# A post-norm decoder layer: x loaded feature-major, ten weight chunks as plain fp32, all remainders on VectorE, the last residual on TensorE

**Trace summary.** The page is one execution under the profiler, slowest core; times in us unless marked ns, Lnnn a source line. Parts: engine busy times, 40 slices in busy tenths (PEclk is TensorE's granted clock), DMA queues, the critical chain, the costliest instruction groups (busy, mean ns, idle before and its releaser), DMA issues.

```text
span 122.8 us, 1472 instructions; the slowest of 8 cores (116.1 to 122.8 us)
## 1 busy us (share of the span) xinstructions
PE 95.6 (78%) x507; PEld 71.8 (58%) x507; DVE 94.2 (77%) x127; ACT 66.9 (55%) x113; POOL 55.0 (45%) x36
## 2 busy tenths in 40 slices
PE   6489988999659822999946999999506999999800
PEld 6386756776337502687724787789405767865500
DVE  0024968899669998999999999997997579788160
ACT  4044749584198994019980799968026468320020
POOL 1000000069203699912569382999970089900010
PEclk9999999999999995589999999999975599999997
DMA  2989999999999999997970997940000000000004
GB/s 54 248 266 312 314 350 340 352 331 328 328 350 354 348 344 330 287 307 268 292 250 25 256 290 295 418 196 0 0 0 0 0 0 0 5 0 0 0 4 146
DMA packets 7446, 24.52 MB, mean 200 GB/s; under 512 B 976, under 2 KB 1456, under 8 KB 7440
## 3 DMA queue, kind: packets, MB, share of 16 engines
q1 hardware_dynamic: 7168, 24.14, 60.5%
q10 hardware_dynamic: 272, 0.30, 0.9%
HBM read 23.97 MB, written 0.46 MB: 199 GB/s over the span
## 4 chain that ended last, share of the span: by engine, by line
DVE 21%; DMA 20%; PE 19%; issue 15%; POOL 13%; ACT 7%; POOLq 0%; DVEq 0%; ACTq 0%
DMA w_raw<-w_all 15%; PE bank L298 6%; POOL w_raw L1046 6%; DVE ln L850 5%; DMA ident<-identity 5%; ACT w_hi L592 4%; DVE k_mix L772 4%; DVE w_lo L751 3%; POOL w_lo L1027 3%; PE bank L308 2%; PE bank L490 2%; PE bank L315 2%; DVE prob L796 2%; POOL b_lo L1027 2%; PE bank L375 2%
## 5 line engine op out<-in xcount | busy, mean ns | idle before, releaser
L1027 POOL TENSOR_TENSOR w_lo<-w_raw,w_hi 128x1024 fp32r<-128x1024 f32 x14 | 37.4, 2684 | 52.5 <-ACT w_hi L592 52.5
L592 ACT ACTIVATE w_hi<-w_raw 128x1024 fp32r<-128x1024 f32 x40 | 41.6, 1055 | 13.4 <-DMA w_raw<-w_all 10.2
L751 DVE TENSOR_TENSOR w_lo<-w_raw,w_hi 128x1024 fp32r<-128x1024 f32 x26 | 33.2, 1297 | 5.6 <-ACT w_hi L592 5.5
L298 PE MATMUL bank<-w_hi,xz_hi 128*112 128x512 f32 x48 | 20.5, 427 | 3.3 <-ACT w_hi L592 3.3
L298 PE MATMUL bank<-w_hi,xz_lo 128*112 128x512 f32 x48 | 19.9, 414 | 0.0
L308 PE MATMUL bank<-w_lo,xz_hi 128*112 128x512 f32 x48 | 15.2, 419 | 0.5 <-POOL w_lo L1027 0.3
L298 PEld LDWEIGHTS bank<-w_hi,xz_hi 128*112 128x112 f32 x48 | 9.0, 187 | 7.8 <-issue 5.3
L298 PEld LDWEIGHTS bank<-w_hi,xz_lo 128*112 128x112 f32 x48 | 9.0, 187 | 2.5
L610 ACT ACTIVATE prob<-prob,shift 112x112 f32<-112x112 f32 x16 | 6.0, 377 | 6.9 <-DVE shift L789 6.9
L308 PEld LDWEIGHTS bank<-w_lo,xz_hi 128*112 128x112 f32 x48 | 7.8, 180 | 3.0 <-POOL w_lo L1027 1.1
L751 DVE TENSOR_TENSOR xz_lo<-bank,xz_hi 128x448 fp32r<-128x448 f32 x4 | 2.5, 620 | 7.5 <-ACT xz_hi L592 7.5
(11 more groups left out here) (120 smaller groups left out, 188.2 us busy)
## 6 DMA issues: line engine op xcount, KB each, us to landing
w_raw<-w_all SPq DMA_DIRECT2D x40, 512.0 KB, 14.5
ct<-ctx_tok SPq DMA_DIRECT2D x3, 512.0 KB, 19.5
b_raw<-lora_b_bias SPq DMA_DIRECT2D x1, 512.0 KB, 8.0
x_in_sb<-x_tok SPq DMA_DIRECT2D x1, 448.0 KB, 5.5
a_raw<-lora_a SPq DMA_DIRECT2D x1, 256.0 KB, 7.5
out<-y SPq DMA_DIRECT2D x2, 112.0 KB, 2.5
out<-y ACTq DMA_DIRECT2D x1, 224.0 KB, 2.5
tables<-rotary_causal SPq DMA_DIRECT2D x1, 112.0 KB, 14.7
```

What stands on the lines that cost most here:

```text
L298: pe.matmul(ACC[g][0:S, :], a[:, k, :], w_hi[c % RING][:, kk, :], start=(k == 0 and a is hi), stop=False)
L592: return act.activation(to, frm, ACT.Copy)
L751: return dve.tensor_tensor(to, a, b.bitcast(F32), ALU.subtract)
L1027: return pool.tensor_tensor(to, a, b.bitcast(F32), ALU.subtract)
```

**Timings so far.**

| | before |
|---|---|
| median of 3 runs | 123.11 us (122.35 to 123.33) |
| profiled execution, slowest core (2) | span 122.8 us |
| spans of the 8 cores | 116.1 to 122.8 us |
| PE busy | 95.6 us, 78% |
| VectorE (DVE) busy | 94.2 us, 77% |
| ScalarE (ACT) busy | 66.9 us, 55% |
| GpSimd (POOL) busy | 55.0 us, 45% |
| DMA | 24.52 MB |
| GpSimd remainders `w_lo` x14 | 37.4 us, 2684 ns each |
| VectorE remainders `w_lo` x26 | 33.2 us, 1297 ns each |

**Reference program.**

```python
# x (8, 112, 1024), ctx (8, 375, 1024), all fp32
q, k, v = x @ Wq, x @ Wk, x @ Wv             # 16 heads of 64; q and k get a rotary embedding
attn = softmax(where(causal, q @ k.T, -1e9) / 8)
x = layernorm(x + (attn @ v) @ Wo)
x = layernorm(x + softmax(x @ ctx.T) @ ctx)  # cross-attention without projections
y = x @ W.T + bias + (x @ A[i].T) @ B[i].T   # i by batch element; rank 16, off for some elements
x = layernorm(x + y)
```

**Change tried.** x is also loaded feature-major (`x_t`), which takes the place of the eight transposes at the start; the token-major x is loaded later. Chunks 0, 1, 2, 3, 6, 9, 12, 15, 18 and 21 (of q, k and v) are multiplied as plain fp32, x_t by the raw weights, two matmuls for a chunk and no splitting. All remainders that are left are on VectorE: of its own 26 weight remainders and GpSimd's 14, 30 stay, and the two of ct and the two of the low-rank factors (`rest_ct`, `rest_low`) come over. GpSimd keeps three memsets and the three powers of the norms. The last residual is a plain fp32 matmul of the identity by each half of z2 (`add_residual`). The order of VectorE's and ScalarE's work changes with it; `round_b` and both `rest_low` now stand in the feed-forward stage.

```diff
-HI_V = []
-REST_V = [0, 1, 2, 3, 4, 5, 6, 7, 8, 10, 12, 13, 14, 15, 17, 23, 27, 28, 29, 31, 34, 35, 36, 37, 38, 39]
-REST_P = [9, 11, 16, 18, 19, 20, 21, 22, 24, 25, 26, 30, 33, 32]
-
-
-def diagonal(c):
-
-    n, first = divmod(c - F0, CK)
-    tiles = [KK * first + kk for kk in range(KK)]
-    return [(k % KK, (k - GROUP * n) * P) for k in tiles if k // GROUP == n]
-
-
-def build(nc, x_tok, w_all, ctx_tok, lora_a, lora_b_bias, starts, route, rotary_causal, identity, out):
+NATIVE = (0, 1, 2, 3, 6, 9, 12, 15, 18, 21)
+SPLIT = [c for c in range(CHUNKS) if c not in NATIVE]
+DONE = [0, 1, 2, 4, 6, 5, 8, 9, 10, 12, 13, 14, 16, 18, 17, 20, 21, 22, 24, 25, 26, 28, 29, 30]
+
+
+def build(nc, x_tok, x_feat, w_all, ctx_tok, lora_a, lora_b_bias, starts, route, rotary_causal, identity, out):
     st = ExitStack()
     with st:
...
-            sp.dma_start(x_in_sb[:, :], x_tok).then_inc(x_in, 16)
-            load_w(*range(0, 9))
+            sp.dma_start(x_t[:, fours(0), :], x_feat[:, fours(0), :]).then_inc(x_t_in[0], 16)
+            load_w(0)
+            sp.dma_start(x_t[:, fours(1), :], x_feat[:, fours(1), :]).then_inc(x_t_in[1], 16)
+            load_w(*range(1, 9))
             sp.dma_start(tables[:, :, :], rotary_causal).then_inc(tables_in, 16)
             load_w(*range(9, 20))
             load_ct(0)
...
             load_ct(1)
             load_w(*range(23, 26))
             load_ct(2)
+            sp.dma_start(x_in_sb[:, :], x_tok).then_inc(x_in, 16)
             load_w(*range(26, 36))
...
+            def native(c):
+
+                g, ck = divmod(c, CK)
+                if ck == 0 and g >= CK:
+                    pe.wait_ge(qk_kept, g - CK + 1)
+                pe.wait_ge(x_t_in[KK * ck // GROUP], 16)
+                wait_raw(pe, c)
+                for kk in range(KK):
+                    k = KK * ck + kk
+                    last = pe.matmul(ACC[g][0:S, :], x_t[:, k, :], w_raw[c % RING][:, kk, :],
+                                     start=(k == 0), stop=(k == KT - 1))
                 last.then_inc(acc_done if ck == CK - 1 else chunk_done, 1)
...
             pe.wait_ge(warm_set, 1)
-            warm_up(WARM_UP[0])
-            pe.wait_ge(ident_in, 16)
-            pe.wait_ge(x_in, 16)
-            for n in range(2):
-                turn_tiles(X_TURN[n], x_in_sb, range(GROUP * n, GROUP * n + GROUP), x_turned)
-            warm_up(WARM_UP[1])
-
-            high(0)
-            high(1)
-            low(0)
-            low(1)
-            high(2)
-            low(2)
-            high(3)
-            low(3)
+            for _ in range(WARM_UP):
+                pe.matmul(WARM[:, :], warm[:, 0:P], warm[:, :], start=True, stop=True)
+
+            native(0)
+            native(1)
+            native(2)
+            native(3)
             high(4)
             high(5)
             low(4)
+            native(6)
             low(5)
-            high(6)
             high(7)
-            low(6)
             low(7)
             high(8)
+            pe.wait_ge(ident_in, 16)
             turn_qk(0)
             low(8)
             turn_qk(1)
-            high(9)
+            native(9)
             score(0)
-            low(9)
             high(10)
+            high(11)
             low(10)
-            high(11)
             low(11)
-            high(12)
+            native(12)
             high(13)
-            low(12)
             high(14)
             low(13)
-            high(15)
             turn_prob(0)
             low(14)
-            low(15)
+            native(15)
             high(16)
             turn_qk(2)
             high(17)
             turn_qk(3)
             low(16)
-            high(18)
+            native(18)
             score(1)
             low(17)
...
+            native(21)
             head_out(0)
...
-            low(21)
             low(22)
             low(23)
...
-                return pe.matmul(ACC[8 + n][0:S, :], a[:, k, :], w[c % RING][:, kk, :],
-                                 start=(k == 0 and a is hz_hi and w is w_hi), stop=(n == 1 and k == KT - 1 and w is w_lo))
+                return pe.matmul(ACC[8 + n][0:S, :], a[:, k, :], w[c % RING][:, kk, :], start=False, stop=(n == 1 and k == KT - 1 and w is w_lo))
+
+            def add_residual(n):
+
+                pe.wait_ge(z_set, 3 + n)
+                pe.wait_ge(cp_rest, 2)
+                pe.matmul(ACC[8 + n][0:S, :], ident[0:S, 0:S], z2[:, half(n)], start=True, stop=False)
...
+            add_residual(0)
             for k in range(GROUP):
                 pe.wait_ge(z_rounded, 3 + k // KK)
                 ffn(0, k, hz_hi, w_hi)
             turn_z(3, z2)
+            add_residual(1)
...
             def round_x(n):
-                act.wait_ge(x_turned, n + 1)
-                copy(xz_hi[:, fours(n), :], four(X_TURN[n])).then_inc(x_rounded, 1)
+                act.wait_ge(x_t_in[n], 16)
+                copy(xz_hi[:, fours(n), :], x_t[:, fours(n), :]).then_inc(x_rounded, 1)
...
             act.wait_ge(warm_set, 1)
             act.activation(table[:, :], warm[:, 0:1], ACT.Exp)
             round_x(0)
-            round_w(0, 1)
             round_x(1)
-            round_w(2, 3, 4, 5)
+            round_w(4, 5)
             keep_qk(0)
-            round_w(6, 7, 8)
+            round_w(7, 8)
             keep_qk(1)
-            round_w(9, 10, 11, 12, 13)
+            round_w(10, 11, 13)
             exponentials(0)
-            round_w(14, 15, 16)
+            round_w(14, 16)
             keep_qk(2)
             round_w(17)
             keep_qk(3)
-            round_w(18, 19)
+            round_w(19)
             keep_prob_t(0)
             exponentials(1)
-            round_w(20, 21)
+            round_w(20)
             exponentials(2)
             round_w(22)
             keep_v(0)
...
             round_z(0, xz_hi)
             round_ct(1)
             round_ct(2)
-            round_w(34, 33)
+            round_w(32, 33)
+            round_z(1, xz_hi)
             round_a()
-            round_z(1, xz_hi)
-            round_b()
             set_x1(0)
             cross_exp(0)
             round_cp(0)
...
             cross_exp(1)
             part_weights()
             round_cp(2)
-            round_w(32, 35)
+            round_w(34, 35)
             round_z2(0)
             round_z2(1)
-            round_w(37)
+            round_w(36)
             round_z(3, hz_hi)
-            round_w(36, 38, 39)
+            round_b()
+            round_w(37, 38, 39)
             act.wait_ge(back_set, 2)
             act.activation(y[:, half(0)], ACC[stage("f0")][0:S, :], ACT.Identity, bias=ln[2][:, 4:5],
                            scale=ln[2][:, 3:4]).then_inc(y_ready_a, 1)
...
                                          op0=ALU.mult, op1=ALU.mult).then_inc(back_set, 1)
 
             def add_attention(n):
+                dve.wait_ge(x_in, 16)
                 dve.wait_ge(acc_done, stage("o0") + n + 1)
                 dve.tensor_tensor(z1[:, half(n)], ACC[stage("o0") + n][0:S, :], x_in_sb[:, half(n)],
                                   ALU.add).then_inc(z_set, 1)
 
             def rest_x(n):
                 dve.wait_ge(x_rounded, n + 1)
-                subtract(xz_lo[:, fours(n), :], four(X_TURN[n]), xz_hi[:, fours(n), :]).then_inc(x_rest, 1)
+                subtract(xz_lo[:, fours(n), :], x_t[:, fours(n), :], xz_hi[:, fours(n), :]).then_inc(x_rest, 1)
 
             def rest_ct(c):
                 dve.wait_ge(ct_rounded, c + 1)
                 dve.wait_ge(ct_turned, 2 * c + 2)
                 subtract(ct_lo[c][:, :], ct[c][:, :], ct_hi[c][:, :]).then_inc(ct_rest_v, 1)
+
+            def rest_low(which):
+                dve.wait_ge(low_rounded, which + 1)
+                lo, raw, hi = ((a_lo[:, :, :], a_raw[:, :, :], a_hi[:, :, :]),
+                               (b_lo[0:RB, :], b_raw[0:RB, :], b_hi[0:RB, :]))[which]
+                subtract(lo, raw, hi).then_inc(low_rest, 1)
 
             def cross_top(p):
 
...
 
             dve.memset(warm[:, :], 1.0).then_inc(warm_set, 1)
             rest_x(0)
-            rest_w(0, 1)
             rest_x(1)
-            rest_w(2, 3, 4, 5)
+            rest_w(4, 5)
             mix_qk(0)
-            rest_w(6, 7, 8)
+            rest_w(7, 8)
             mix_qk(1)
             rotate_qk(0)
             rotate_qk(1)
-            rest_w(10)
+            rest_w(10, 11)
             mask_and_top(0)
             mask_and_top(1)
-            rest_w(12, 13)
+            rest_w(13)
             normalise(0)
-            rest_w(14, 15)
+            rest_w(14)
             mix_qk(2)
-            rest_w(17)
+            rest_w(16)
             mix_qk(3)
             rotate_qk(2)
             rotate_qk(3)
-            centre_ct(0)
+            rest_w(17)
             mask_and_top(2)
             normalise(1)
             mask_and_top(3)
+            rest_w(19)
+            centre_ct(0)
             keep_prob_t(0)
             normalise(2)
+            rest_w(20)
+            normalise(3)
```

(124 more changed lines are left out.)

**After the run.** The edit cost 4.5% of the run time.

The changed kernel takes 128.91 us (median of 4 runs, 127.92 to 130.03), the kernel before 123.22 us beside it. The ratio is 1.045, with a 95% interval of 1.036 to 1.054: slower.

The account below looks back on a forecast made before the run. No single engine was taken to bound the kernel: VectorE and TensorE take turns waiting. 123.1 - 6 - 5 + 5 + 1.7 = 118.8, and 2 more off for closer cores: forecast 117.0 us, range 112.5 to 121.5.

Parts of the forecast that it names:

- The cross-attention, -6: Cross-attention: 5.7 us of the stretched 112x1 operation and about 1 us of half-clock matmuls go, remainders give about 1 back: -6.
- The last stage, +5 for the queue and +1.7 for the residual: Feed-forward stage: low-rank products wait for remainders queued on VectorE, +5 with the rest of that queue; residual products +1.7.
- the release of the low-rank products: Feed-forward stage: low-rank products wait for both low-rank remainders on VectorE, about 10 us after z2, against 3.9 from stage start.
- The residual "on the path": Feed-forward stage: both plain fp32 residual products lie on the path and add 1.7 us.
- The projection, -5: Ahead of cross-attention: VectorE loses some 14 us of stretches, gains about 6 of remainders; output projection ends 5 us earlier.
- The price of plain fp32, 1.7 us a chunk: q, k and v on TensorE: a native chunk takes 1.7 us instead of 1.5; ten add 2 us, mostly under the loads.
- Two us for cores that stand closer: Whole kernel: the slowest core should stand closer to the others, which ended up to 6.7 us earlier; 2 us more off.
- The way to a slower kernel that the prediction named: VectorE with every remainder paces the whole: nothing gained to the projection, last queue costs 8, about 126 us; slower 0.07.

**Why the prediction was wrong.**

The forecast was 117.0 us, faster; the kernel took 128.91, slower than 123.22. The main cause of the measured outcome is the order of VectorE's work in the last stage: the two low-rank remainders stand behind the statistics and the choice of the adapter, and the kept low-rank product ahead of the last three weight remainders. TensorE waits 4.4 and 1.6 us there. The first wait is followed by matmuls at half clock on all eight cores, the second on six. With only that order edited the kernel took 122.08 us, 0.988 of the kernel before (0.984 to 0.993). A second cause lies ahead of the output projection: the remainders that moved to VectorE and the order that they stand in make one stretch 9.1 us longer, behind another in which 7.0 were gained.

- **The cross-attention, -6: right.** It went from 18.9 to 12.6 us. The 112x1 operation that held it took 5.85 us while GpSimd ran and 0.16 without. The Trainium skill, "SBUF — State Buffer", section "SBUF: two separate sides", says that a VectorE operation with two inputs in SBUF and a GpSimd one that reads SBUF need the same pair of ports, an exclusive lock, so that the loser blocks for the whole instruction of the other. The traces agree that it blocks, and here it was for longer than one instruction: with GpSimd's work kept, such an operation took 5.68 us and ended at 83.90 us, with the third of three GpSimd remainders that left no gap (83.89).
- **The last stage, +5 for the queue and +1.7 for the residual: a step that failed by size.** It grew by about 12 us, on the profiled core by 11.5. There the sum is 4.4 and 1.6 of waiting, 1.3 for a longer way to the first wait (the residual products stand on it), and 3.9 for half clock, worked out from the timelines: the 24 low-rank products 2.6 us instead of 1.4, six products behind them 2.6 instead of 1.4, and the second pair of low-rank additions with six more 3.8 instead of 2.3. The queue was priced well (5 against 6.0), and so was the release of the low-rank products, about 10 us after z2 (9.8). The clock that falls behind its waits was left out, though the trace of before showed it in the cross-attention and the prediction counted it there. Its price is not the same on every core: the first fall is worth 2.6 us, the second nothing on two cores and up to 2.6 on the others. With TensorE kept busy through the first wait by 17 spare products, the clock stayed up until the second gap; on five cores it fell there and the stage took 26.2 us, on three it did not and the stage took 23.2 us, and the time fell by 1.5 us. With the order edited the clock was never lost: 18.8 us for the stage.
- **The residual "on the path": wrong here.** Without it the low-rank products were still released by VectorE's queue, 9.4 us after z2 (9.8 with it), the wait for it grew from 4.4 to 4.9 us, and the kernel took 129.16 us, no less.
- **The projection, -5: the step that failed by sign.** It ends 2.1 us later on the median core, and only 1.9 earlier than on the slowest core of before. Two halves hide in this number. Up to VectorE's start on the third of the four blocks of attention scores the change gains 7.0 us (50.7 to 43.7); from there to the projection it loses 9.1 (26.5 to 35.6). The first comes from plain fp32 and the feature-major x, at least for the most part: alone they bring the third block to 46.7, the projection from 77.2 to 73.5 us and the kernel to 117.85 us (ratio 0.950, 0.942 to 0.957). The second comes from what moved to VectorE, which has 12 weight remainders between the two points, 5 before. The prediction set 6 us of remainders added over the whole way against 14 us of stretches gone. But plain fp32 takes remainders away ahead of the third block, and the others are added behind it, where they stand ahead of operands that TensorE waits for: 4.1 us for weight remainders and 2.1 for the turned probabilities. With the statistics of ct left out, 4.5 us of VectorE's work, the 35.6 us became 32.5; with eight remainders back on GpSimd 32.8, and not 26.8 as with plain fp32 alone, though VectorE's weight remainders are the same 5. The cause of these last 6 us is open: the place of the ct work ahead of the turned probabilities is a candidate, since TensorE waited there for 3.8 us, and for 0.7 with the old order, but that order was not tried in the changed kernel.
- **The price of plain fp32, 1.7 us a chunk: right, by luck.** The chain of the changed kernel has 1.72 us for such a chunk, two products of 512 columns. The prediction read the price from ten products of 128 columns in 2.16 us. Those are ten records of five products: the kernel before has 12 warm-up products, and its profile page has 24 records of them. And the five ran at about half pace: two rounded products right behind them start at 11.07 and 11.50 us, 0.43 us apart, two others soon after at 12.72 and 12.96, 0.24 apart. The two misreadings cancel. The prediction took plain fp32 as a small loss hidden under the loads; with the feature-major x it was the part that gains. That it does so by taking away remainders ahead of operands is argued, not tested by itself. The Trainium skill, "FP8 and Floating Point Precision", section "TensorE Precision Notes", has true fp32 as four passes through the array; the trace agrees, with 0.86 us for 512 columns against 0.235 for a rounded product.
- **Two us for cores that stand closer: counted twice.** They do stand closer (124.7 to 126.7 us against 116.1 to 122.8), but the prediction was worked out from the slowest core of the kernel before, so its lateness was in the other terms already. On the median core the profiled span grew by 7.9 us (117.9 to 125.8), on the slowest by 3.9. Taken off 118.8 the two also give 116.8, not the 117.0 of the forecast.
- **The way to a slower kernel that the prediction named** (nothing gained up to the projection, 8 us for the last queue, 126 us) comes nearest to what happened; the last stage cost 12 and the kernel took 128.91. The prediction gave a slower kernel 7%.

**What to carry to other kernels.**

When work moves to an engine with a fixed order, look up for each operand that another engine waits for what now stands ahead of it; the sum of busy times says little, and where work leaves matters as much as where it arrives. Price a new wait of TensorE with the products behind it at half clock, and remember that one gap further on can take back what filling the first one gained. A change of several parts should be priced part by part: here one part alone made the kernel 5% faster, and the rest lost 11 us. And before a stage is compared between two kernels, look how much it differs between cores and between executions of the same code: here 2.6 us for the last stage, 2.2 us for the end of the projection.

**What the runs showed of the hardware.**

- TensorE's granted clock fell to 0.50 behind an idle time of 4.4 us on all eight cores. Behind a later stretch that was half empty (1.4 of 3 us busy), with full work at 1.00 before it, it fell again on six cores and stayed at 1.00 on two. With waits of 0.76 and 0.24 us it stayed at 1.00 up to the last product. At half clock 24 low-rank products took 2.6 us instead of 1.4.
- A VectorE operation on 112x1 elements waited through three GpSimd instructions in a row (5.68 us; 5.85 in the kernel before), not through one. Without them it took 0.16 us.
- The cores of the kernel before differ by 7.8 us at the end of the projection (74.5 to 82.3 us), those of the changed kernel, with GpSimd nearly idle, by 2.1 us (78.5 to 80.5). But with the same work up to there they differed by 3.9 us in the kernel with only the last stage's order edited and by 3.4 without the last residual, as much as with plain fp32 alone and GpSimd at work (3.5 us, 72.1 to 75.5), and by 1.7 us with eight remainders back on GpSimd. What makes the spread is open; an idle GpSimd alone does not narrow it.
